# Another instruction order in every stage of a fused attention and mixture-of-experts layer: weighted values before the next scores, down-projection between norm transpose and gate

## The edit

Nothing is computed differently; instructions are only put in another order within each engine's list. In the loop over the middle stages (s = 4 to 12):

- PE: the weighted values of a tile move from behind the next tile's scores and norm transpose to the end of the stage, behind the second gate and up. The down-projection moves from behind the first gate and up to in front of them. The transposes of probabilities and of products alternate.
- ACT: the value copies move behind the key and query copies of the same tile; the copies of the products are split, one ahead of the first copy of the probabilities and one at the end of the stage.
- POOL: router weights and both products with them follow directly behind the picks of the same tile, at the end of the stage instead of at the start of the next.
- DVE: the second gate and up products and the second statistics move to the end of the stage, followed by the turning of the values.

The lists of the first four tiles and of the last three are written anew to fit. Leaving out those of ACT, POOL and DVE:

```diff
--- before.py
+++ after.py
@@ -376,38 +376,38 @@
...
             for s in range(4, 13):
                 second_norm(s - 3)
-                copy_values(s)
                 copy_second_norm(s - 3)
                 copy_keys(s + 1)
                 copy_queries(s + 1)
+                copy_values(s + 1)
+                exponentials(s, 0)
                 tanh(s - 3, 0)
-                exponentials(s, 0)
                 exponentials(s, 1)
+                copy_products(s - 4, 0)
+                copy_probs(s, 0)
                 top_ratio(s - 3)
-                copy_probs(s, 0)
-                copy_products(s - 4, 0)
-                copy_products(s - 4, 1)
                 copy_probs(s, 1)
                 tanh(s - 3, 1)
...
@@ -470,26 +470,26 @@
...
             for s in range(4, 13):
-                router_weights(s - 4)
-                weigh(pool, s - 4, 0)
-                weigh(pool, s - 4, 1)
                 masked_keys(pool, s + 1)
                 second_inverse_root(s - 2)
                 top_share(s - 3)
                 top_picks(s - 3)
+                router_weights(s - 3)
+                weigh(pool, s - 3, 0)
+                weigh(pool, s - 3, 1)
                 if s % ROOTS == ROOTS - 1:
                     first_inverse_roots((s + 1) // ROOTS)
...
@@ -629,60 +629,59 @@
...
             for s in range(4, 13):
-                gated(s - 4, 1)
-                second_stats(s - 2)
                 maximum(s)
                 second_norm_rest(s - 3)
-                gated_up(s - 4, 1)
-                values_turned(s - 1)
                 shift(s, 0)
                 shift(s, 1)
                 inverse_denominators(s - 1)
-                second_mean(s - 2)
+                divided_values(s - 1)
+                if s >= 5:
+                    second_residual(s - 5)
                 router_logits(s - 3)
-                divided_values(s - 1)
-                router_max(s - 3)
+                attention_output(s - 1)
                 if s + 4 < n_tiles:
                     tile_mean(s + 4)
-                attention_output(s - 1)
                 gated(s - 3, 0)
-                if s >= 5:
-                    second_residual(s - 5)
-                router_index(s - 3)
+                router_max(s - 3)
                 gated_up(s - 3, 0)
                 if s + 5 < n_tiles:
                     tile_stats(s + 5)
                 first_residual(s - 1)
+                second_stats(s - 1)
+                router_index(s - 3)
+                gated(s - 3, 1)
+                second_mean(s - 1)
+                gated_up(s - 3, 1)
+                values_turned(s)
...
@@ -839,38 +838,38 @@
             keep_warm(1, ps_u)
             projections(0); projections(1); scores(0); projections(2); keep_warm(5, ps_o); scores(1)
             probs_transposed(0, 0); probs_transposed(0, 1); keep_warm(3, ps_o); weighted_values(0); scores(2)
-            probs_transposed(1, 0); projections(3); probs_transposed(1, 1); output_projection(0); weighted_values(1)
+            probs_transposed(1, 0); probs_transposed(1, 1); output_projection(0); projections(3); weighted_values(1)
             scores(3); probs_transposed(2, 0); probs_transposed(2, 1); output_projection(1); projections(4)
-            second_norm_transposed(0); weighted_values(2); gate(0, 0); up(0, 0); probs_transposed(3, 0)
-            probs_transposed(3, 1); output_projection(2); gate(0, 1); up(0, 1)
+            second_norm_transposed(0); weighted_values(2); up(0, 0); gate(0, 0); probs_transposed(3, 0)
+            probs_transposed(3, 1); output_projection(2); gate(0, 1); weighted_values(3); up(0, 1)
             for s in range(4, 13):
                 scores(s)
                 second_norm_transposed(s - 3)
-                weighted_values(s - 1)
                 projections(s + 1)
+                if s >= 5:
+                    down(s - 5)
                 gate(s - 3, 0)
                 up(s - 3, 0)
-                if s >= 5:
-                    down(s - 5)
+                products_transposed(s - 4, 0)
                 probs_transposed(s, 0)
-                products_transposed(s - 4, 0)
                 products_transposed(s - 4, 1)
+                output_projection(s - 1)
                 probs_transposed(s, 1)
-                output_projection(s - 1)
                 gate(s - 3, 1)
                 up(s - 3, 1)
-            scores(13); second_norm_transposed(10); weighted_values(12); projections(14); gate(10, 0); up(10, 0)
-            down(8); products_transposed(9, 0); probs_transposed(13, 0); products_transposed(9, 1)
-            probs_transposed(13, 1); output_projection(12); gate(10, 1); up(10, 1); weighted_values(13)
-            second_norm_transposed(11); scores(14); gate(11, 0); up(11, 0); down(9); projections(15)
-            products_transposed(10, 0); probs_transposed(14, 0); probs_transposed(14, 1); products_transposed(10, 1)
-            output_projection(13); gate(11, 1); up(11, 1); weighted_values(14); second_norm_transposed(12)
-            scores(15); up(12, 0); gate(12, 0); down(10); gate(12, 1); probs_transposed(15, 0)
-            products_transposed(11, 0); up(12, 1); second_norm_transposed(13); probs_transposed(15, 1)
-            products_transposed(11, 1); output_projection(14); gate(13, 0); weighted_values(15); up(13, 0)
-            gate(13, 1); down(11); up(13, 1); second_norm_transposed(14); products_transposed(12, 0)
-            output_projection(15); products_transposed(12, 1); gate(14, 0); gate(14, 1); up(14, 0); down(12)
-            up(14, 1); second_norm_transposed(15); pe.wait_ge(pT_copied[1], n_tiles); keep_warm(2, s_banks[1])
+                weighted_values(s)
+            scores(13); second_norm_transposed(10); projections(14); down(8); gate(10, 0); up(10, 0)
+            probs_transposed(13, 0); products_transposed(9, 0); gate(10, 1); probs_transposed(13, 1)
+            output_projection(12); products_transposed(9, 1); up(10, 1); second_norm_transposed(11)
+            weighted_values(13); scores(14); gate(11, 0); up(11, 0); projections(15); down(9)
+            probs_transposed(14, 0); gate(11, 1); probs_transposed(14, 1); products_transposed(10, 0)
+            products_transposed(10, 1); output_projection(13); up(11, 1); second_norm_transposed(12); scores(15)
+            weighted_values(14); gate(12, 0); up(12, 0); down(10); gate(12, 1); probs_transposed(15, 0)
+            products_transposed(11, 0); products_transposed(11, 1); up(12, 1); second_norm_transposed(13)
+            probs_transposed(15, 1); output_projection(14); gate(13, 0); weighted_values(15); up(13, 0)
+            products_transposed(12, 0); gate(13, 1); down(11); up(13, 1); second_norm_transposed(14)
+            products_transposed(12, 1); output_projection(15); gate(14, 0); up(14, 0); gate(14, 1); up(14, 1)
+            down(12); second_norm_transposed(15); pe.wait_ge(pT_copied[1], n_tiles); keep_warm(2, s_banks[1])
             products_transposed(13, 0); products_transposed(13, 1); gate(15, 0); up(15, 0); gate(15, 1); down(13)
             products_transposed(14, 0); products_transposed(14, 1); up(15, 1); down(14); products_transposed(15, 0)
```

More of the change, by code:

```diff
@@ L377, in copy_products @@
                          hT_bank(f).rearrange("p (c t) -> p c t", t=P)).then_inc(hT_copied[f], 1)
[L379 to L385, removed]
+            copy_keys(0); copy_queries(0); copy_values(0); copy_keys(1); copy_queries(1); copy_keys(2)
+            copy_queries(2); copy_values(1); exponentials(0, 0); exponentials(0, 1); gate_factors()
+            copy_probs(0, 0); copy_probs(0, 1); round_weights(0); exponentials(1, 0); exponentials(1, 1)
+            copy_values(2); copy_probs(1, 0); copy_probs(1, 1); copy_keys(3); round_weights(1); copy_queries(3)
+            exponentials(2, 0); exponentials(2, 1); copy_values(3); copy_probs(2, 0); second_norm(0)
+            copy_probs(2, 1); copy_second_norm(0); exponentials(3, 0); copy_keys(4); exponentials(3, 1); tanh(0, 0)
+            copy_probs(3, 0); copy_probs(3, 1); top_ratio(0); copy_queries(4); tanh(0, 1); copy_values(4)
             for s in range(4, 13):
                 second_norm(s - 3)
-                copy_values(s)
                 copy_second_norm(s - 3)
@@ L391, in _ @@
                 copy_queries(s + 1)
+                copy_values(s + 1)
+                exponentials(s, 0)
                 tanh(s - 3, 0)
-                exponentials(s, 0)
                 exponentials(s, 1)
+                copy_products(s - 4, 0)
+                copy_probs(s, 0)
                 top_ratio(s - 3)
-                copy_probs(s, 0)
-                copy_products(s - 4, 0)
-                copy_products(s - 4, 1)
                 copy_probs(s, 1)
                 tanh(s - 3, 1)
-            second_norm(10); copy_values(13); copy_second_norm(10); copy_keys(14); copy_queries(14); tanh(10, 0)
@@ L402, in _ @@
[L402 to L410, removed]
+                copy_products(s - 4, 1)
```

(71 more changed lines are left out.)

## What the kernel has to compute

```python
def xattn(q_in, kv):                       # 16 heads of 8 features, w_q, w_k, w_v, w_o 128x128
    q, k, v = q_in @ w_q.T, kv @ w_k.T, kv @ w_v.T
    attn = softmax(einsum('bqhd,bkhd->bhqk', q, k) * 8 ** -0.5)
    return einsum('bhqk,bkhd->bqhd', attn, v).reshape(B, T, 128) @ w_o.T

def ffn(xf):                               # 8 experts of 64, top 2, and a shared one of 128
    logits = xf @ Wr + expert_bias
    rw = top-2 softmax of logits, zero elsewhere
    h = silu(xf @ Wg[e]) * (xf @ Wu[e])
    return sum_e rw[e] * (h @ Wd[e]) + (silu(xf @ Sg) * (xf @ Su)) @ Sd

x = x + tanh(g_xattn) * xattn(layernorm(x), ctx)
x = x + tanh(g_ffn) * ffn(layernorm(x))
```

## Where the time went without the edit

| | |
|---|---|
| time, median of 3 runs | 134.74 us (134.68 to 135.13) |
| the profiled execution's own time | 134.72 us |
| its span in the profile | 132.9 us |
| TensorE (PE) busy | 123.2 us, 93% |
| VectorE (DVE) busy | 112.7 us, 85% |
| ScalarE (ACT) busy | 97.3 us, 73% |
| GpSimd (POOL) busy | 93.8 us, 71% |
| granted TensorE clock | 0.998 of full |
| chain that ended last | PE 35%, DVE 24%, ACT 23%, issue 9%, DMA 5% |

### One profiled run, no edit

The page is one execution under the profiler, slowest core; times in us unless marked ns, Lnnn a source line. Parts: engine busy times, 40 slices in busy tenths (PEclk is TensorE's granted clock), DMA queues, the critical chain, the costliest instruction groups (busy, mean ns, idle before and its releaser), DMA issues.

```text
span 132.9 us, 4393 instructions
## 1 busy us (share of the span) xinstructions
PE 123.2 (93%) x1512; PEld 105.7 (80%) x1512; DVE 112.7 (85%) x365; ACT 97.3 (73%) x278; POOL 93.8 (71%) x218
## 2 busy tenths in 40 slices
PE   6997789997999999999999999998999999999972
PEld 6985657776697979797988979796978878889862
DVE  3099899999898989898989989898999999977851
ACT  2369999969698797969696969697686969655620
POOL 1056336989788787898786869998658787888520
PEclk9999999999999999999999999999999999999999
DMA  4996010000002010201011010102000000000010
GB/s 113 252 395 250 5 39 2 7 0 5 0 2 59 5 59 5 59 7 51 11 26 39 20 44 0 59 7 62 0 25 0 22 5 0 20 25 20 2 39 20
DMA packets 5637, 5.86 MB, mean 44 GB/s; under 512 B 624, under 2 KB 4848, under 8 KB 5616
## 3 DMA queue, kind: packets, MB, share of 16 engines
q1 hardware_dynamic: 5040, 5.05, 12.3%
q10 hardware_dynamic: 576, 0.53, 1.3%
HBM read 4.54 MB, written 1.05 MB: 42 GB/s over the span
## 4 chain that ended last, share of the span: by engine, by line
PE 35%; DVE 24%; ACT 23%; issue 9%; DMA 5%; ACTq 1%; DVEq 0%
PE ps_o L831 7%; DVE sg L590 6%; ACT hT L376 6%; ACT pT L351 5%; DMA cb<-consts_b 5%; ACT th L366 5%; PE ps_o L760 4%; ACT probs L345 4%; DVE row_max L523 3%; DVE probs L530 3%; PE ps_g L779 3%; PE ps_s L745 3%; PE ps_g L783 3%; PE ps_qkv L706 3%; PE ps_g L785 2%
## 5 line engine op out<-in xcount | busy, mean ns | idle before, releaser
L247 POOL TENSOR_TENSOR hw<-hu,rw 128x256 f32<-128x256 f32 (+1 forms) x31 | 22.2, 726 | 7.6 <-DVE hu L597 6.5
L258 POOL TENSOR_TENSOR km<-kT,ca 128x512 f32<-128x512 f32 x15 | 15.7, 1046 | 11.6 <-ACT kT L320 11.6
L345 ACT ACTIVATE probs<-probs,rstd 128x512 f32<-128x512 f32 x32 | 21.8, 717 | 0.3 <-DVE probs L530 0.2
L831 PE MATMUL ps_o<-we,hT 128*128 128x128 f32 x160 | 20.6, 276 | 0.6 <-ACT hT L376 0.6
L831 PEld LDWEIGHTS ps_o<-we,hT 128*128 128x128 f32 x160 | 19.9, 191 | 0.9 <-issue 0.9
L530 DVE TENSOR_TENSOR probs<-ps_s,row_max 128x512 f32<-128x512 f32 x32 | 20.4, 668 | 0.1
L523 DVE TENSOR_REDUCE row_max<-ps_s 128x16 f32<-128x1024 f32 x16 | 19.3, 1209 | 0.3 <-PE ps_s L728 0.3
L590 DVE SCALAR_TENSOR_TENSOR sg<-th,ps_g 128x384 f32<-128x384 f32 (+1 forms) x30 | 14.3, 478 | 6.0 <-ACT th L366 5.7
L745 PE MATMUL ps_s<-cb,probs 128*128 128x128 f32 x104 | 15.5, 274 | 1.0 <-ACT probs L345 1.0
L366 ACT ACTIVATE th<-ps_g 128x384 f32<-128x384 f32 (+1 forms) x30 | 13.6, 453 | 3.8 <-PE ps_g L785 3.1
L351 ACT COPY pT<-ps_s 128x512 f32<-128x512 f32 x26 | 15.5, 596 | 1.2 <-PE ps_s L745 0.2
(11 more groups left out here) (121 smaller groups left out, 318.2 us busy)
## 6 DMA issues: line engine op xcount, KB each, us to landing
ctx<-ctx_x SPq DMA_DIRECT2D x13, 128.0 KB, 2.3
out<-x_all SPq DMA_DIRECT2D x16, 64.0 KB, 1.5
x_all<-x SPq DMA_DIRECT2D x2, 384.0 KB, 7.6
we<-w_ffn SPq DMA_DIRECT2D x1, 576.0 KB, 7.8
we<-w_ffn SPq DMA_DIRECT2D x1, 388.0 KB, 6.2
ctx<-ctx_x ACTq DMA_DIRECT2D x3, 128.0 KB, 5.5
ca<-consts_a SPq DMA_DIRECT2D x1, 258.0 KB, 3.2
x_all<-x SPq DMA_DIRECT2D x1, 256.0 KB, 5.3
```

The lines of the kernel that those rows point to most:

```text
L247: eng.tensor_tensor(hw[:, part[f]].rearrange("p (e f) -> p e f", f=FE), hu[:, part[f]].rearrange("p (e f) -> p e f", f=FE), rw[:, e0:e1].r ...
L345: act.activation(half, half, ACT.Exp, scale=rstd1[:, t:t + 1]).then_inc(probs_ready[c], 1)
L831: mm = pe.matmul(Y2, hT[:, c, :], we[:, E_D + P * c:E_D + P * (c + 1)], start=(c == 0), stop=(c == CHUNKS - 1))
```

## Timing with the edit

The edit cost 2.3% of the run time.

The change makes the kernel slower: 137.87 us (137.86 to 138.27, four runs) against 134.88 us (134.68 to 135.13, four runs), a ratio of 1.0228 with a 95% interval of 1.0201 to 1.0255. That is 2.99 us more, where 1.35 us less was forecast. The profiled execution took 137.86 us with a span of 136.0 us, at a granted clock of 1.0 (0.998 before).

The account below looks back on a forecast made before the run. TensorE was taken as nearly the limit of the middle stages (busy 55.72 of 57.00 us). Nine stages gain 0.15 us each, start and end nothing: 134.74 - 1.35 = 133.4 us, range 131.7 to 135.6.

Parts of the forecast that it names:

- its sum over the middle stages: Middle stages: 0.15 of 0.26 us of TensorE waits gained in each of nine stages, 1.35 us in all.
- TensorE is nearly the limit of the middle stages: Middle stages: TensorE busy 55.72 of 57.00 us, with 0.26 us of waits in a 7.10 us stage.
- The wait between scores and norm transpose: Middle stages, TensorE: 0.14 us from the scores' end to the norm transpose, waiting for the previous tile's second gated product.
- Those two waits go away: Middle stages, TensorE: the change removes 0.12 us before the scores and 0.14 us before the norm transpose.
- just fitting: Middle stages, ScalarE: about 5.7 us of busy time a stage just fits as one burst into 6.85 us.
- the strongest way to the slow side: Products' second copy, last on ScalarE, delays each scores 0.1 us; new end loses 0.5 us: 136.1 us; chance of slower 0.20.
- Start and end at no change, 1 us either way: Before and after the middle stages: no change in time, uncertain by 1 us either way.

## Afterwards

### Why the prediction was wrong

The main cause of the slowdown is one instruction group on GpSimd, the inverse roots of the first norm for four tiles at a time (0.20 + 1.04 us, once in four stages). The change leaves them at the end of the stage but puts the router weights and two weighing products in front (1.64 us from start to start), and the next stage's exponentials need the roots at once. ScalarE waits 1.2 us in each of two stages, which take 8.24 us instead of 7.10. Put back ahead of the products in the changed kernel, the roots return 1.66 of the 2.99 us (137.87 to 136.21 us). Moved behind the products in the kernel before, they alone cost 1.69 us (134.88 to 136.57 us).

The step of the prediction that failed is its sum over the middle stages: nine stages taken as alike, each 0.15 us shorter, with nothing put down for GpSimd, though the change moves work in GpSimd's list. Two of the nine became 1.1 us longer, and the others stayed at about 7.1 us.

Point by point:

- **TensorE is nearly the limit of the middle stages, with 0.26 us of waits in 7.10 us: right, one of the two waits read too small.** Its work did not change (123.2 and 123.1 us busy). The wait between scores and norm transpose was taken as 0.14 us from a modelled end. By starts it is 0.21 us: the norm transpose started 0.83 us after the scores (69.38 and 70.21 us), and starts 0.62 us after them now that nothing holds it.
- **Those two waits go away: right, but nothing was gained.** Scores and norm transpose follow without a gap after the change. A wait of about the same size appears in front of the weighted values. The timeline of TensorE after has it:

```profile
71.73 0.69 PE L727 MATMUL ps_s<-km,qT 32*64 32x256 f32 x16
72.35 0.33 PE L778 MATMUL ps_g<-cb,x2ln 128*128 128x128 f32 x1
...
77.82 0.28 PE L784 MATMUL ps_u<-we_hi,x2l 128*128 128x256 f32 x1
78.22 0.65 PE L759 MATMUL ps_o<-pT,vx 128*32 128x64 f32 x32
78.83 0.69 PE L727 MATMUL ps_s<-km,qT 32*64 32x256 f32 x16
```

  The weighted values start 0.40 us after the last pass of the second up, where passes start 0.12 us apart, so 0.28 us are idle. The gain of 0.15 us in each of nine stages rested on ScalarE's summed busy time of 5.7 us "just fitting". A sum says nothing of the order: ScalarE now idles for 1.26 us while it waits for the transposed norm and the projections, and then has all of its work in one row:

```profile
72.78 0.27 ACT L362 CAST x2h<-ps_g 128x128 fp32r<-128x128 f32 x1 [0.86 <-PE ps_g L778]
73.44 0.27 ACT L320 COPY kT<-ps_qkv 128x128 f32<-128x128 f32 x1 [0.40 <-PE ps_qkv L711]
```

- **What holds the plain stage.** Two closed paths, each of which leaves a point in one stage and comes back to it in the next, run almost without a wait in the trace after. The timelines of ScalarE and VectorE:

```profile
74.70 0.73 ACT L345 ACTIVATE probs<-probs,rstd 128x512 f32<-128x512 f32 x1
...
77.48 0.60 ACT L351 COPY pT<-ps_s 128x512 f32<-128x512 f32 x1
77.95 0.41 ACT L366 ACTIVATE th<-ps_g 128x256 f32<-128x256 f32 x1
...
81.80 0.72 ACT L345 ACTIVATE probs<-probs,rstd 128x512 f32<-128x512 f32 x1
...
78.46 0.42 DVE L590 SCALAR_TENSOR_TENSOR sg<-th,ps_g 128x256 f32<-128x256 f32 x1
...
79.72 1.19 DVE L523 TENSOR_REDUCE row_max<-ps_s 128x16 f32<-128x1024 f32 x1
80.83 0.27 DVE L572 TENSOR_TENSOR x2l<-ps_g,x2h 128x128 fp32r<-128x128 f32 x1
81.03 1.27 DVE L530 TENSOR_TENSOR probs<-ps_s,row_max 128x512 f32<-128x512 f32 x2
```

  The ring: exponential 74.70, second tanh 77.95 (+3.25), second gated product 78.46 (+0.51), maximum 79.72 (+1.26), shift 81.03 (+1.31), next exponential 81.80 (+0.77), 7.10 us in all. The row: scores 71.73, key copy 73.44 (+1.71), exponential 74.70 (+1.26), second copy of the probabilities 77.48 (+2.78), weighted values 78.22 (+0.74), scores 78.83 (+0.61), again 7.10 us. Any such chain of starts adds up to the stage's length; it holds the stage only if no step in it has slack, and that is what the cuts test. With 0.4 us of value copies cut from the row, alone or with VectorE's statistics cut too, the stage stayed at 7.10 us and, in the run with both, the exponential waited 0.51 us for the shift: the ring holds. With 0.5 us of the maximum cut from the ring (134.51 us in all) it fell only to 7.06 us, with the exponential right behind the value copies, 1.21 us after the key copy: the row holds, and had 0.05 us of slack before. That both must be shortened is what these runs point to; none shortened both without making another path longer, and none of the new order had its plain stages steadily below 7.06 us. That TensorE's own work would allow about 6.8 us (7.10 - 0.28) is an estimate from the timeline only.

- **As the strongest way to the slow side the forecast named the products' second copy, last on ScalarE, at 0.1 us a stage and 0.5 us at the end, giving 136.1 us (above its own range, which ended at 135.6): the direction of this rival was right, its mechanism wrong.** Neither the row nor the copy made a plain stage longer. The danger was on GpSimd, whose list was not followed: the diff showed weights and products moving in front of the roots. Before, the roots ended 2.05 us after the scores of stage 8 began and the exponential started at 3.65 us. After, they end at 4.08 us, while the exponential could start at 2.96 us, as it does with the roots put back.
- **Start and end at no change, 1 us either way: inside that, on its slow side.** The first pass of the second gate has the same matmuls ahead of it in both orders. Up to this pass in stage 7 the changed kernel takes 0.32 us more (54.59 against 54.27 us), and from the one in stage 12 to the end 0.58 us more (43.64 against 43.06 us). The start's share is hardly clear of the scatter of single traces: with the old lists of the first tiles the pass of stage 7 stands at 54.10, 54.27 and 54.50 us in three kernels, with the new ones at 54.46 to 54.59 us in eight. The new loop with early roots between the old start and the old end took 135.95 us, no clear difference from 136.21. But there TensorE waits 1.06 us in stage 13 for VectorE's split of the transposed norm, a loss that belongs to this joint (8.15 us between the passes of stages 12 and 13, 7.37 before), so it says nothing of the new end lists. Where they lose their time stays open.
- **What is left of the loss with the roots put back, 1.33 us,** is 1.2 us of span, and by the same passes 0.25 of it lie in the start, 0.3 in each of the two stages with roots (7.47 and 7.48 us against 7.17), of which the stages between give 0.1 back, and 0.4 in the end. In those two stages GpSimd's masked keys come later and VectorE's division behind them takes 0.67 us instead of 0.29, and the output projection waits 0.23 us for it; before the change the division took 0.50 us there and the output projection did not wait. No run takes this collision away alone. By the Trainium skill, "SBUF — State Buffer", section "SBUF: two separate sides", a VectorE instruction with two SBUF inputs and a GpSimd instruction that reads SBUF need the same port pair: the one that starts first has it for the whole instruction, and the other is blocked. The trace agrees with it for the masked keys (0.67 us for a division of 0.29), but not for the small roots, as shown below.

### What to carry to other kernels

When products, copies or any other work move in an engine's list, look for rare work beside them (once in four stages here) and ask for its first user: a plain stage does not show it, and 1.1 us in each of two stages outweighed all else. Compare two orders at a mark with the same work ahead of it, not at the same named instruction. An idle time of TensorE in front of one wait is only gained if the closed path through the other engines gets shorter too, so add up that path in start-to-start times before forecasting a gain, and expect a second path right behind the first.

### What the runs showed of the hardware

VectorE's division with both inputs in SBUF (L545) takes 0.29 us, but when it starts while one of GpSimd's wide instructions runs (masked keys, weighing products, split of the weights, 256 to 776 elements a partition), it ends no sooner than 0.13 to 0.16 us after that one's record, in all eleven traces. Its own record grows, and no wait is shown. The largest case is in the start of the changed kernel, where it meets the split of the weights:

```profile
15.05 1.18 DVE L545 TENSOR_TENSOR attn<-pv,rden 128x128 f32<-128x128 f32 x1
...
14.23 1.84 POOL L428 TENSOR_TENSOR we_lo<-we,we_hi 128x776 fp32r<-128x776 f32 x1 [2.72 <-ACT we_hi L312]
```

GpSimd's record ends at 16.07 us, the division at 16.23. Before, VectorE stood in its shifts, which read PSUM, for most of that split (from 12.77 to 14.62 us), and the same division took 0.29 us. Three more cases fit: with the roots put back, the masked keys that end at 60.49 us (division to 60.65); with ScalarE's ratio moved to the end of its stage as well, the products to 74.42 (74.56); with half of the row maxima left out, the masked keys to 74.16 (74.31).

Not every GpSimd instruction on SBUF does this. In stage 8 of the changed kernel the division starts in the middle of the late roots, which write 4 elements a partition and run from 59.43 to 60.47 us, and still takes its 0.29 us:

```profile
60.05 0.29 DVE L545 TENSOR_TENSOR attn<-pv,rden 128x128 f32<-128x128 f32 x1
```

It was not expected that moving one 0.2 us instruction of ScalarE, the ratio, would reach VectorE by this way: it made GpSimd later and the division 0.49 us long, and plain stages stayed at 7.12 us, though the kernel as a whole took 135.53 instead of 136.21 us.
